# A transformer layer on one core, rewritten with features on partitions: stationary weights, projections as a stage of their own, q and k through DRAM

## The chip, the cores and the metric

One core of one Trainium2 chip. The metric is device microseconds of the one launch, the median of the timed runs. What the host does before the launch (laying inputs out) and after it is outside the metric.

## The reference

For each of 8 batch rows x is 1024 tokens by 512 features, float32:

```python
sa, ca, ga, sb, cb, gb = (silu(c) @ wmod).reshape(8, 6, 1, 512)   # ga, gb: magnitude at least 0.25, sign kept
h = layernorm(x) * (1 + ca) + sa
q, k, v = h @ wq, h @ wk, h @ wv                                  # 4 heads of 128; rotary turn on the first 64 of q and k
p = softmax(causal(q @ k.T / 128))
x = x + ga * ((p @ v) @ wo)
h = layernorm(x) * (1 + cb) + sb
x = x + gb * (relu(h @ W1 + b1) @ W2 + b2)                        # 2048 hidden units
```

## The kernel before, in words

Every product is made from a high and a low part of each operand, as three matmuls (high by high, high by low, low by high) in the type fp32r: `three` (L526 in attention, L1175 in ffn). So each operand must be split: ScalarE copies the high part out of PSUM, VectorE subtracts it for the low part.

There are three stages. `prepare` (L141) makes the six modulation rows, stores them in a DRAM table and splits the projection weights. `attention` (L303) runs over 8 batch rows of 32 steps (4 heads by 8 token tiles of 128), written by `batch_rows` (L124) as a first row, a loop over the middle rows, a last row and a tail. `ffn` (L1009) runs over 16 groups of 512 tokens.

A step of attention on TensorE (`body`, which calls the functions below) holds, in this order: `scores` of this head and tile (L553), one or two chunks of `transpose_probs` and `attend` of the probabilities of the head being finished, a token tile's layer norm turned by 4 transposes (`turn_ln`, L622), `project` of the next head's q, k and v for a tile (12 matmuls with h as the stationary operand and 384 columns of weights moving, L528 to L530), and `turn`, which turns q and k of the tile before by two transposes (L550, L551), since they come out with tokens on partitions and are needed with features on them. Rows b - 1 get their output product (`output`, 12 matmuls of 512 columns) in the steps of `WO_STEP`. The softmax of a step (VectorE's maximum L838, ScalarE's exponential L738, VectorE's reciprocal L843, GpSimd's normalising L956 and L962) and the splitting of the turned probabilities (L718, L832) go on meanwhile, and `project` stands between `transpose_probs` and the `attend` that needs them.

VectorE also does the layer norm (L860 to L874), the rotary turn (L800 to L808) and the gate (L889), GpSimd the residual (L978).

In ffn a group is 16 blocks of `up` (12 matmuls, W1 stationary, 512 tokens moving) and `down` (12 matmuls, the activated block stationary, 512 columns of W2 moving), with four token tiles of the next group's layer norm turned (`turn`, L1187) at blocks 7, 9, 11 and 13.

SyncE issues every transfer, in the order in which its program stands.

Of the kernel before, what the change touches and what calls it, by code (L numbers as in the profile page):

```python
# [14 lines left out]
P = 128  # L30
# [8 lines left out]
QKV = 3 * DH  # L39
# [3 lines left out]
STEPS = H * NT  # L43
CHUNKS = NT + NT // 2
GT = 4
GROUPS = NT // GT

SA, CA, GA, SB, CB, GB, B2G = range(7)
WO_STEP = [1, 2, 4, 5, 7, 8, 10, 11]
WO_TAIL = [1, 2, 3, 4, 5, 6, 7, 8]  # L50


LN_STEP = [17, 19, 21, 23, 25, 26, 28, 30]
TAIL_STEPS = 10
X_EARLY = 2
W1_PIECE = 1024
W1_STAGES = KB * T // W1_PIECE

W1_LOAD = {"last": [24, 24, 24, 24, 27, 29, 31], "tail": [2]}
W1_SPLIT = {"last": [25, 27, 29, 31], "tail": [1, 3, 5, 7]}  # L60


def p_column(i):

    return P * (i * (i + 1) // 2)


def chunks_of(i):


    return [2 * i, 2 * i + 1] if i < NT // 2 else [NT // 2 + i]


class Step:


    def __init__(self, b, k, kind):
        self.b, self.k, self.kind = b, k, kind
        self.h, self.i = divmod(k, NT)
        self.n = b * STEPS + k  # L80
        self.scores = kind != "tail"
        self.project = self.has_project(k)

        self.natural = (kind not in ("first", "tail")) if k == 0 else self.has_project(k - 1)
        self.turn = kind != "tail" if k < 2 else self.has_project(k - 2)

        wo_step = {"first": [], "tail": WO_TAIL}.get(kind, WO_STEP)
        self.out = [j for j, s in enumerate(wo_step) if s == k]
        self.gate = [j for j, s in enumerate(wo_step) if s + 1 == k]

    def has_project(self, k):
        return self.kind in ("first", "middle") or (self.kind == "last" and k < STEPS - NT)

    def has_chunk(self, s):

        if s < NT:
            return not (self.kind == "first" and self.h == 0 or self.kind == "tail" and self.h > 0)
        return self.kind != "tail"

    def chunk_count(self, s):  # L100

        return self.b * (H * CHUNKS) + self.h * CHUNKS + s + 1 - NT

    def chunk(self, s):

        if s < 0:
            return 0, GT - 1, (self.h + 1) % 2
        if s < NT:
            return 1, s, (self.h + 1) % 2
        return 0, s - NT, self.h % 2  # L110

    def w1_pieces(self, schedule):

        before = 0 if self.kind == "last" else len(schedule["last"])
        return [before + m for m, k in enumerate(schedule.get(self.kind, [])) if k == self.k]

    def ln(self, step):


        known = self.kind in ("first", "middle") and self.k - step in LN_STEP  # L120
        return LN_STEP.index(self.k - step) if known else None


def batch_rows(engine, body):  # L124

    body(0, "first", STEPS)
    with engine.Fori(1, B - 1) as b:
        body(b, "middle", STEPS)
    body(B - 1, "last", STEPS)
    body(B, "tail", TAIL_STEPS)  # L130


def wait_alone(engine, semaphore, value, passed, at_least):


    value = value if isinstance(value, int) else engine.to_reg(value)
    engine.wait_ge(passed, at_least)
    engine.wait_ge(semaphore, value)


def prepare(nc, t, mod_table, w):  # L141

    with ExitStack() as ctx:
        def sb(name, shape, dt=F32):
            return ctx.enter_context(nc.sbuf_tensor(name, shape, dt))
# [33 lines left out]

        finish = [GA, GB, CA, SA, CB, SB]  # L180

        block = ctx.enter_context(nc.Block())

        def parts(j, kb):

# [1306 lines left out]
```

## Time and profile before

| | |
|---|---|
| timed runs | 2914.53, 2916.13, 2916.22 us; median 2916.13 |
| span of the profiled execution | 2914.3 us (first to last instruction) |
| median less that span | 1.8 us |
| TensorE busy / weight loads busy | 97% / 84% |
| VectorE, ScalarE, GpSimd busy | 51%, 39%, 25% |
| DMA | 121 MB, 42 GB/s on average |
| mean granted TensorE clock | 0.990 |

The profile gives the span of one execution and no separate device time for it; the difference of the median to the span is in the table. A matmul's own duration contains the way of its result through the array, so TensorE's time for a stream of matmuls is read from the distance between starts, and "busy" is no measure of what they cost.

### The profile page before, as it was taken

Reading aid. Unit: us, or ns where it says so; the run is one execution under the profiler, and the core shown is the slowest. Engines: PE = TensorE matmul, PEld = TensorE weight load, DVE = VectorE, ACT = ScalarE, POOL = GpSimd, SP = SyncE. Lnnn points to the kernel's source line nnn. Section 1 sums busy time; section 2 is a strip of 40 time slices with the busy share of each in tenths; the row PEclk is TensorE's granted clock in tenths of the full one; section 3 lists DMA queues with packets and bytes.
Section 4 is the critical chain, followed back from the end, with each engine's and each line's share of the span. In section 5 each row is a group of like instructions: output and inputs, shape, how many; then the busy total and the mean of one; then the engine's idle time right before and its main releaser. Section 6 shows DMA issues by size and latency. Waiting matters only on the chain.

```text
span 2914.3 us, 44230 instructions
## 1 busy us (share of the span) xinstructions
PE 2839.9 (97%) x14768; PEld 2436.8 (84%) x14768; DVE 1484.8 (51%) x3874; ACT 1143.2 (39%) x2725; POOL 736.5 (25%) x685
## 2 busy tenths in 40 slices
PE   6999999999999999999879999999999999999999
PEld 3898989889898988999658888888888888888887
DVE  5696877868677686866542323223232223232221
ACT  2565555545555554555422222222222222222222
POOL 2333333333333333333621111111111111111110
PEclk8999999999999999999979999999999999999999
DMA  6001111020111101101231000110001100001000
GB/s 193 25 29 46 41 38 54 25 69 23 45 44 34 59 27 48 44 30 40 95 109 40 13 32 29 34 40 34 11 29 34 40 34 26 15 33 40 33 15 15
DMA packets 71166, 121.42 MB, mean 42 GB/s; under 512 B 11512, under 2 KB 17912, under 8 KB 70920
## 3 DMA queue, kind: packets, MB, share of 16 engines
q1 hardware_dynamic: 70928, 118.27, 12.5%
q8 instruction: 146, 2.39, 0.3%
q14 instruction: 92, 0.75, 0.1%
HBM read 84.58 MB, written 33.67 MB: 41 GB/s over the span
## 4 chain that ended last, share of the span: by engine, by line
PE 49%; DVE 1%; DMA 0%; issue 0%; SPq 0%; ACT 0%; DVEq 0%
PE a_ps L1176 8%; PE a_ps L1178 8%; PE a_ps L1177 8%; PE z_ps L1178 8%; PE z_ps L1177 8%; PE z_ps L1176 8%; PE ln_ps L1187 1%; DMA x_group<-x 0%; DVE x_normed L1301 0%; DVE x_normed L1305 0%; DVE h2T_lo L1311 0%; DVE z_gated L1332 0%; DVE stats L1290 0%; SPq L1125 0%; DVE x_group L1369 0%
## 5 line engine op out<-in xcount | busy, mean ns | idle before, releaser
L1317 DVE TENSOR_TENSOR aT_lo<-relu,aT_hi 128x512 fp32r<-128x512 f32 x256 | 190.1, 743 | 910.2 <-ACT aT_hi L1250 910.2
L1249 ACT ACTIVATE relu<-a_ps,b_cols 128x512 f32<-128x512 f32 x256 | 176.6, 690 | 939.5 <-PE a_ps L1178 939.5
L962 POOL TENSOR_SCALAR probs<-probs,inv_sum 128x128 f32<-128x128 f32 (+2 forms) x192 | 301.3, 1569 | 514.9 <-DVE inv_sum L843 514.9
L1176 PE MATMUL a_ps<-h2T_hi,w_hi 128*128 128x512 f32 x1024 | 406.3, 397 | 1.4 <-DVE h2T_lo L1311 1.4
L1178 PE MATMUL a_ps<-h2T_hi,w_lo 128*128 128x512 f32 x1024 | 400.5, 391 | 0.0
L1177 PE MATMUL a_ps<-h2T_lo,w_hi 128*128 128x512 f32 x1024 | 400.1, 391 | 0.0
L1178 PE MATMUL z_ps<-w_hi,aT_lo 128*128 128x512 f32 x1024 | 398.8, 389 | 0.0
L1176 PE MATMUL z_ps<-w_hi,aT_hi 128*128 128x512 f32 x1024 | 398.7, 389 | 0.0
L1177 PE MATMUL z_ps<-w_lo,aT_hi 128*128 128x512 f32 x1024 | 398.7, 389 | 0.0
L528 PE MATMUL qkv_ps<-wqkv_hi,hT_hi 128*128 128x384 f32 x1024 | 366.9, 358 | 1.1 <-ACT qkv_natural L684 0.8
L530 PE MATMUL qkv_ps<-wqkv_hi,hT_lo 128*128 128x384 f32 x1024 | 346.9, 339 | 0.0
L529 PE MATMUL qkv_ps<-wqkv_lo,hT_hi 128*128 128x384 f32 x1024 | 345.7, 338 | 0.0
L718 ACT ACTIVATE pT_hi<-pT_ps 128x512 fp32r<-128x512 f32 (+3 forms) x384 | 189.8, 494 | 266.0 <-PE pT_ps L586 265.7
L838 DVE TENSOR_REDUCE neg_max<-scores_ps 128x1 f32<-128x128 f32 (+7 forms) x256 | 192.3, 751 | 117.0 <-PE scores_ps L566 102.8
L832 DVE TENSOR_TENSOR pT_lo<-pT_ps,pT_hi 128x512 fp32r<-128x512 f32 (+3 forms) x384 | 211.8, 551 | 52.3 <-ACT pT_hi L718 49.3
L1176 PEld LDWEIGHTS a_ps<-h2T_hi,w_hi 128*128 128x128 f32 x1024 | 193.2, 189 | 40.9 <-DVE h2T_lo L1311 1.8
L1178 PEld LDWEIGHTS a_ps<-h2T_hi,w_lo 128*128 128x128 f32 x1024 | 192.9, 188 | 41.1
L1178 PEld LDWEIGHTS z_ps<-w_hi,aT_lo 128*128 128x128 f32 x1024 | 192.3, 188 | 39.9
L1176 PEld LDWEIGHTS z_ps<-w_hi,aT_hi 128*128 128x128 f32 x1024 | 192.2, 188 | 39.9
L1177 PEld LDWEIGHTS z_ps<-w_lo,aT_hi 128*128 128x128 f32 x1024 | 192.3, 188 | 39.8
L1177 PEld LDWEIGHTS a_ps<-h2T_lo,w_hi 128*128 128x128 f32 x1024 | 193.3, 189 | 38.5
L684 ACT ACTIVATE qkv_natural<-qkv_ps 128x384 f32<-128x384 f32 x256 | 125.8, 491 | 201.3 <-PE qkv_ps L530 192.0
(119 smaller groups left out, 5440.0 us busy)
## 6 DMA issues: line engine op xcount, KB each, us to landing
x_res<-in_x SPq DMA_DIRECT2D x60, 256.0 KB, 2.7
x_ln<-in_x SPq DMA_DIRECT2D x60, 256.0 KB, 2.7
x<-x_res SPq DMA_DIRECT2D x60, 256.0 KB, 2.1
x_group<-x SPq DMA_DIRECT2D x15, 1024.0 KB, 5.4
out<-x_group SPq DMA_DIRECT2D x15, 1024.0 KB, 4.6
wmod_stage<-in_wmod SPq DMA_DIRECT2D x8, 768.0 KB, 10.6
w_stage<-in_W SPq DMA_DIRECT2D x8, 512.0 KB, 4.2
x_group<-in_W SPq DMA_DIRECT2D x8, 512.0 KB, 3.9
```

The source lines that it names most:

```text
L528: pe.matmul(out, a_hi, b_hi, start=start, stop=False)
L529: pe.matmul(out, a_hi, b_lo, start=False, stop=False)
L530: return pe.matmul(out, a_lo, b_hi, start=False, stop=stop)
L718: act.activation(pT_hi[:, s % 2, c0:], pT_ps[s % 2][:, c0:], ACT.Copy).then_inc(pT_hi_done, 1)
L832: dve.tensor_tensor(pT_lo[:, s % 2, c0:], pT_ps[s % 2][:, c0:], pT_hi[:, s % 2, c0:].bitcast(F32), ALU.subtract).then_inc(pT_lo_done, 1)
L838: dve.tensor_reduce(neg_max[:, i:i + 1], s_ps[:, 0:(i + 1) * P], AX.X, ALU.max, negate=True).then_inc(max_done, 1)
L962: pool.tensor_scalar(p, p, inv_sum[:, i:i + 1], None, ALU.mult).then_inc(probs_done, 1)
L1176: pe.matmul(out_ps, a_hi, b_hi, start=start, stop=False)
L1177: pe.matmul(out_ps, a_hi, b_lo, start=False, stop=False)
L1178: return pe.matmul(out_ps, a_lo, b_hi, start=False, stop=stop)
L1249: act.activation(relu[:, i % 2, :], a_ps[i % 2][:], ACT.Relu, bias=b1_cols[:, i:i + 1])
L1317: dve.tensor_tensor(aT_lo[:, i % 2, :], relu[:, i % 2, :], aT_hi[:, i % 2, :].bitcast(F32), ALU.subtract).then_inc(a_lo_done, 1)
```

## The change

The whole program is written anew. The host hands in x a second time, transposed (`xT`), the projection weights with their columns grouped by kind (the even halves of the rotary part of all heads, the odd halves, the rest) and W1 in blocks, and it transposes the result.

Modulation becomes columns (`mod`, features on partitions) instead of rows in DRAM. A projection stage runs first over 16 chunks of 512 tokens: the layer norm of a chunk is taken from the natural x on VectorE, its mean and inverse deviation go to DRAM as 4-byte pieces, come back broadcast over the partitions, and are applied to xT (VectorE `centre`, GpSimd `scale`, ScalarE `normalised`, VectorE `hT_low`). Then 12 blocks follow (E even, O odd, S rest, for q and k; V), each 12 matmuls of 512 columns, in a ring of 4 PSUM banks. For E, O and S the weights are stationary, so q and k come out turned; for V h is stationary. VectorE makes the rotary products out of PSUM, GpSimd adds them, both parts are stored in DRAM through rings of 6 and 3 buffers.

The attention stage runs over 32 heads of 12 slots, nothing projected in it. A head's q, k and v are loaded from DRAM. In a slot TensorE turns a chunk of probabilities, does one tile's scores (in 8 of 12 slots) or an output product of the row before (2 slots of 12, 64 in all), and attends the chunk turned a slot earlier. The first scores lie in the last projection chunk. ffn has both products with weights stationary; its layer norm sums over partitions by 4 matmuls a group with a matrix of 1/512, and its variance goes through DRAM to columns, back as inverse deviation, broadcast. The loops are written out.

Cut to its core:

```diff
-            def project(b, h, i, kbs):
...
-            def turn(n, i):
-                pe.wait_ge(rotated, n + 1)
-                if not (isinstance(n, int) and n == 0):
-                    pe.wait_ge(qk_lo_done, n)
-                pe.transpose(turn_ps[:, 0:P], nat[:, i % 2, 0:DH], ident[:])
...
-            def turn_ln(b, i):
...
+BLOCKS = [("E", 0), ("O", 0), ("V", 0), ("S", 0), ("S", 1), ("V", 1),
+          ("E", 1), ("O", 1), ("V", 2), ("S", 2), ("S", 3), ("V", 3)]
+QK_STAGES, V_STAGES, RES = 6, 3, 3
+SCORE_SLOT = [-2, -1, 1, 2, 4, 5, 7, 8]
+LAG = 9
+LAST_SLOT = SLOTS * HEADS + LAG - 1
+SUM_AT, MEAN_AT, CENTER_AT, SQUARE_AT, VAR_AT, ROW_AT = 4, 5, 6, 7, 8, 9
+OUTPUT_AT = [(0, 3), (0, 6), (1, 0), (1, 3), (2, 0), (2, 3), (3, 0), (3, 3)]
+OUTPUT_EARLY = [(0, 2), (0, 4), (0, 6), (1, 0), (1, 2), (1, 4), (1, 6), (2, 0)]
+OUTPUT_LAST = [(0, 2), (0, 4), (0, 6), (0, 8)]
...
+            def store_stats(n):
+                sp.wait_ge(rstd_done, n + 1)
+                for i in range(TILES):
+                    sp.dma_start(stat_d[n, :, i, :].rearrange("s p -> p s"), mv[:, n % 2, i, :],
+                                 allow_slow_non_contiguous=True).then_inc(stat_out, 16)
+            def load_stats(n):
+                sp.wait_ge(stat_out, 16 * TILES * (n + 1))
+                if n >= 2:
+                    sp.wait_ge(scaled, KB * (n - 1))
+                sp.dma_start(mr[:, n % 2].rearrange("p s t -> p (s t)"),
+                             stat_d[n].rearrange("s i p -> (s i p)").partition_broadcast(P)).then_inc(mr_in[n % 2], 16)
...
+            def variance_to_columns(f):
+                sp.wait_ge(row_done, f + 1)
+                sp.dma_start(var_d[f].rearrange("(a t) -> a t", a=1), tmp(f)["row"][:]).then_inc(row_out, 16)
+                sp.wait_ge(row_out, 16 * (f + 1))
+                if f > 0:
+                    sp.wait_ge(cols_out, 16 * f)
+                sp.dma_start(var_cols[:], var_d[f].rearrange("(p j) -> p j", p=P)).then_inc(cols_in, 16)
+            def deviation_to_rows(f):
+                sp.wait_ge(rstd2_done, f + 1)
+                sp.dma_start(rstd_d[f].rearrange("(p j) -> p j", p=P), var_cols[:]).then_inc(cols_out, 16)
+                sp.wait_ge(cols_out, 16 * (f + 1))
+                sp.dma_start(tmp(f)["s1"][:], rstd_d[f].partition_broadcast(P)).then_inc(rstd_rows_in, 16)
...
+            def project(n, s):
+                kind, j = BLOCKS[s]
+                index = n * len(BLOCKS) + s
+                hi, lo = hT_hi[n % 2], hT_lo[n % 2]
+                if s == 0:
+                    pe.wait_ge(hT_lo_done, KB * (n + 1))
+                    if n == 0:
+                        pe.wait_ge(weights_lo, 2)
+                if n == 0 and s == 2:
+                    pe.wait_ge(weights_lo_pool, 1)
+                if index >= 4:
+                    m, s4 = divmod(index - 4, len(BLOCKS))
+                    kind4, j4 = BLOCKS[s4]
+                    if kind4 == "V":
+                        pe.wait_ge(v_lo_done, m * TILES + j4 + 1)
+                    elif kind4 == "S":
+                        pe.wait_ge(skip_lo_done, m * 4 + j4 + 1)
+                    else:
+                        pe.wait_ge(products_done, m * 2 + j4 + 1)
+                for kb in range(KB):
+                    if kind == "V":
+                        cols = slice(j * P, (j + 1) * P)
+                        ins = three(pe, ring[index % 4], hi[:, kb, cols], lo[:, kb, cols], wv_hi[:, kb, :], wv_lo[:, kb, :],
+                                    kb == 0, kb == KB - 1)
+                    else:
+                        w = WEIGHT_COLUMN[kind, j]
+                        cols = slice(w * P, (w + 1) * P)
+                        ins = three(pe, ring[index % 4], wqk_hi[:, kb, cols], wqk_lo[:, kb, cols], hi[:, kb, :], lo[:, kb, :],
+                                    kb == 0, kb == KB - 1)
+                ins.then_inc(block_done, 1)
...
+            def statistics(f, out, made, done):
+                pe.wait_ge(made, f + 1)
+                pe.matmul(out, mean_of[:], tmp(f)["hi"][:], start=True, stop=False)
+                pe.matmul(out, mean_of[:], tmp(f)["lo"][:], start=False, stop=True).then_inc(done, 1)
...
+            for n in range(CHUNKS):
+                for s in range(len(BLOCKS)):
+                    project(n, s)
+                    if n == CHUNKS - 1:
+                        filler(s - 4)
+                    if n in (2, 5) and s == 1:
+                        turn_modulation(1 if n == 2 else 2)
+                if n in (1, 4):
+                    modulation(1 if n == 1 else 2)
...
+            for slot in range(8, LAST_SLOT + 1):
+                c = slot - LAG
+                if c + 1 < SLOTS * HEADS:
+                    turn_probs(c + 1)
+                filler(slot)
+                if c >= 0:
+                    attend(c)
+                if slot == LAST_SLOT - 10:
+                    pe.wait_ge(exp_done, NT * HEADS)
+                    statistics(0, mean_ps, sum_lo, mean_done)
+                if slot == LAST_SLOT - 4:
+                    statistics(0, var_ps, square_lo, var_done)
...
+            def slot_work(slot):
+                c = slot - LAG
+                if 0 <= c + 1 < SLOTS * HEADS:
+                    turned_high(c + 1)
+                found = scores_at(slot - 1)
+                if found:
+                    exps(*found)
+                if c >= 0:
+                    attended_high(c)
...
+            def inverse(g, i):
+                dve.wait_ge(exp_done, g * NT + i + 1)
+                if g > 1 and i == 0:
+                    dve.wait_ge(norm_done, NT * (g - 1))
+                dve.reciprocal(inv_sum[:, g % 2, i:i + 1], row_sum[:, g % 2, i:i + 1]).then_inc(inv_done, 1)
+                if i == NT - 1:
+                    dve.wait_ge(inv_done, NT * (g + 1))
+                    p = probs[:, p_column(i):p_column(i) + CW]
+                    dve.tensor_scalar(p, p, inv_sum[:, g % 2, i:i + 1], None, ALU.mult).then_inc(last_norm_done, 1)
...
+            def slot_work(slot):
+                c = slot - LAG
+                if 0 <= c + 1 < SLOTS * HEADS:
+                    turned_low(c + 1)
+                found = scores_at(slot)
+                if found:
+                    maxima(*found)
+                found = scores_at(slot - 1)
+                if found:
+                    inverse(*found)
+                unit = output_at(slot)
+                if unit:
+                    residual(*unit)
+                if c >= 0:
+                    attended_low(c)
...
+            for n in range(CHUNKS):
+                for s in range(len(BLOCKS)):
+                    block_low(n, s)
+                    if n + 2 < CHUNKS and s < 4:
+                        statistics(n + 2, s)
+                    if n + 1 < CHUNKS and 4 <= s <= 7:
+                        centre(n + 1, s - 4)
+                    if n + 1 < CHUNKS and 7 <= s <= 10:
+                        hT_low(n + 1, s - 7)
+                    if n in (2, 5) and s == 3:
+                        modulation(1 if n == 2 else 2)
...
+            def scale(n, kb):
+                pool.wait_ge(centred, n * KB + kb + 1)
+                x = xt[:, n % 2, kb, :]
+                pool.tensor_tensor(x, x, mr[:, n % 2, 1, :], ALU.mult).then_inc(scaled, 1)
+            def rotate(n, j):
+                pool.wait_ge(products_done, n * 2 + j + 1)
+                if n > 0 or j > 0:
+                    pool.wait_ge(rot_lo_done, n * 4 + 2 * j)
+                pool.tensor_tensor(rot[:, 0, :], products[:, 0, :], products[:, 2, :], ALU.subtract).then_inc(rotated_done, 1)
+                pool.tensor_tensor(rot[:, 1, :], products[:, 1, :], products[:, 3, :], ALU.add).then_inc(rotated_done, 1)
...
+            for n in range(CHUNKS):
+                for s in range(len(BLOCKS)):
+                    if s == 2:
+                        rotate(n, 0)
+                    if s == 3:
+                        rotated_low(n, 0)
+                    if s == 4 and n + 2 < CHUNKS:
+                        deviation(n + 2)
+                    if n + 1 < CHUNKS and 4 <= s <= 7:
+                        scale(n + 1, s - 4)
+                    if s == 8:
+                        rotate(n, 1)
+                    if s == 9:
+                        rotated_low(n, 1)
+                    if n == CHUNKS - 1:
...
+        "x": x, "xT": x.transpose(0, 2, 1), "wo": given["L0_attn_wo"], "W1": w1, "W2": given["L0_ffn_W2"],
```

## Rows read from the trace of the kernel before

**Rows 1.** The page, its busy line
```profile
PE 2839.9 (97%) x14768; PEld 2436.8 (84%) x14768; DVE 1484.8 (51%) x3874; ACT 1143.2 (39%) x2725; POOL 736.5 (25%) x685
```

**Rows 2.** Windows: stretch, its length, busy (instructions) by engine, clock, DMA share, GB/s
```profile
604.00:790.00 186.00, 184.95 (x1112) 167.03 (x1111) 137.05 (x428) 100.13 (x282) 67.39 (x55) 1.00 0.14 45
```

**Rows 3.** Waits of PE, 100 to 1440, the longest: us in total, times, longest
```profile
PE scores_ps L528 <- DVE kT_lo L819: 4.8, 4, 1.4
```

**Rows 4.** Timeline of SyncE's queue (start, duration): once a row, once a group
```profile
303.26 0.35 SPq L468 DMA_DIRECT2D row_ga<-mod_table  x1
...
1169.05 0.35 SPq L468 DMA_DIRECT2D row_ga<-mod_table  x1
...
2473.42 0.41 SPq L1135 DMA_DIRECT2D out<-x_group  x1
...
2829.16 0.39 SPq L1135 DMA_DIRECT2D out<-x_group  x1
```

**Rows 5.** Timeline of PE in ffn: ten matmuls of 512 columns apart
```profile
2501.09 0.39 PE L1178 MATMUL a_ps<-h2T_hi,w_lo 128*128 128x512 f32 x1
...
2503.36 0.39 PE L1176 MATMUL z_ps<-w_hi,aT_hi 128*128 128x512 f32 x1
```

**Rows 6.** Timeline of PE in a middle row's step
```profile
627.98 0.34 PE L528 MATMUL qkv_ps<-wqkv_hi,hT_hi 128*128 128x384 f32 x1
...
629.05 0.27 PE L550 MATMUL turn_ps<-ident,qkv_natural 128*128 128x128 f32 x1
629.16 0.27 PE L551 MATMUL turn_ps<-ident,qkv_natural 128*128 128x128 f32 x1
629.27 0.60 PE L586 MATMUL pT_ps<-ident,probs 128*128 128x128 f32 x4
629.63 0.48 PE L528 MATMUL o_ps<-pT_hi,v_hi 128*128 128x512 f32 x1
```

**Rows 7.** Timeline of PE: first projection, last of attention, first two pieces of ffn
```profile
50.05 0.67 PE L528 MATMUL qkv_ps<-wqkv_hi,hT_hi 128*128 128x384 f32 x1
...
1455.72 0.39 PE L530 MATMUL qkv_ps<-wo_hi,qT_lo 128*128 128x512 f32 x1
...
1470.87 1.12 PE L1187 MATMUL ln_ps<-ident,x_normed 128*128 128x128 f32 x4 [14.76 <-DVE x_normed L1305]
...
1483.18 0.79 PE L1176 MATMUL a_ps<-h2T_hi,w_hi 128*128 128x512 f32 x1 [1.41 <-DVE h2T_lo L1311]
```

**Rows 8.** Groups by shape: busy, mean ns, idle before
```profile
L832 DVE TENSOR_TENSOR pT_lo<-pT_ps,pT_hi 128x512 fp32r<-128x512 f32 x192 | 131.9, 687 | 49.3 <-ACT pT_hi L718 46.3
L838 DVE TENSOR_REDUCE neg_max<-scores_ps 128x1 f32<-128x1024 f32 x32 | 39.1, 1223 | 33.7 <-PE scores_ps L566 33.7
L718 ACT ACTIVATE pT_hi<-pT_ps 128x512 fp32r<-128x512 f32 x192 | 115.6, 602 | 113.0 <-PE pT_ps L586 112.7
L738 ACT ACTIVATE probs<-scores_ps,neg_max 128x1024 f32<-128x1024 f32 x32 | 35.6, 1114 | 16.9 <-DVE neg_max L838 16.9
L962 POOL TENSOR_SCALAR probs<-probs,inv_sum 128x896 f32<-128x896 f32 x32 | 80.9, 2528 | 66.6 <-DVE inv_sum L843 66.6
L1388 POOL TENSOR_TENSOR x_group<-x_group,row_b2g 128x512 f32<-128x512 f32 x64 | 83.1, 1300 | 325.8 <-DVE x_normed L1305 325.8
```

**Rows 9.** Windows, columns as in rows 2: DMA at work
```profile
12.00:16.00 4.00, 4.00 (x8) 0.78 (x7) 0.00 (x0) 0.00 (x0) 0.00 (x0) 1.00 1.03 429
24.00:28.00 4.00, 4.00 (x11) 0.90 (x10) 0.50 (x1) 1.16 (x3) 0.00 (x0) 1.00 1.21 290
...
47.00:51.00 4.00, 2.11 (x9) 1.74 (x9) 3.83 (x8) 1.17 (x2) 2.31 (x4) 0.50 0.95 347
...
1464.00:1470.00 6.00, 0.00 (x0) 0.00 (x0) 1.70 (x4) 0.00 (x0) 1.27 (x3) 0.50 0.90 209
```

**Rows 10.** DMA issues: size, median us to landing
```profile
c_cols<-in_c SPq DMA_DIRECT2D x4, 4.0 KB, 3.3
```

**Rows 11.** One line's instructions: shortest, median, longest in ns
```profile
L800 DVE TENSOR_TENSOR by_cos<-qkv_natural,cos x256: 276/282/3281, 56.4 to 1394.0; 128x128 f32<-128x128 f32 x128
```

More of the change, by code:

```diff
@@ L38 @@
 HALF = ROT // 2
-QKV = 3 * DH
 EPS = 1e-5
@@ L63, in p_column @@
+NORM_AT = [11, 12, 13, 14]
+W_PIECES = IB // 2
+W1_AT, W2_AT = [1, 2, 3, 4], [0, 2, 5, 6, 7, 8, 9]
+KIB = 1024
+PLACE = {
+    "wqk_hi": 3, "wqk_lo": 19, "wv_hi": 35, "wv_lo": 43, "hT1": 51, "hT0": 67,
+    "xt": 83, "xn": 99, "mr": 115, "cos": 123, "sin": 127, "products": 131, "rotated": 139,
[5 rows of a table added]
+}
 def p_column(i):
     return P * (i * (i + 1) // 2)
[L68 to L121, printed above, removed]
@@ L124, in batch_rows, with chunk_of @@
[L124 to L141, printed above, removed]
-    with ExitStack() as ctx:
-        def sb(name, shape, dt=F32):
-            return ctx.enter_context(nc.sbuf_tensor(name, shape, dt))
+def chunk_of(c):
+    g, k = divmod(c, SLOTS)
+    return (g, 0, k) if k < 4 else (g, 1, k - 4)
@@ new lines, in scores_at, with output_at @@
+def scores_at(slot):
+    for g in (slot // SLOTS, slot // SLOTS + 1):
+        if 0 <= g < HEADS and slot - g * SLOTS in SCORE_SLOT:
+            return g, SCORE_SLOT.index(slot - g * SLOTS)
+    return None
+OUTPUT_AT = [(0, 3), (0, 6), (1, 0), (1, 3), (2, 0), (2, 3), (3, 0), (3, 3)]
+OUTPUT_EARLY = [(0, 2), (0, 4), (0, 6), (1, 0), (1, 2), (1, 4), (1, 6), (2, 0)]
+OUTPUT_LAST = [(0, 2), (0, 4), (0, 6), (0, 8)]
+def output_at(slot):
+    g, k = divmod(slot, SLOTS)
+    b, h = divmod(g, H)
+    where = {B - 1: OUTPUT_EARLY, B: OUTPUT_LAST}.get(b, OUTPUT_AT)
+    if b == 0 or (h, k) not in where:
+        return None
+    return 8 * (b - 1) + where.index((h, k)), 0 if k == 0 else 1
@@ new lines, in outputs_before, with filler @@
+            def outputs_before(slot):
+                return sum(output_at(s) is not None for s in range(slot))
+            def filler(slot):
+                found = scores_at(slot)
+                if found:
+                    scores(*found)
+                unit = output_at(slot)
+                if unit:
+                    g, at = divmod(slot, SLOTS)
+                    groups = 2 * (g - 1) + 1 if unit[1] == 1 else 2 * (g - 1)
+                    output(unit[0], {"bank": unit[1], "groups": groups, "units": unit[0]})
@@ new lines, in _ @@
+            dve.wait_ge(silu_steps, 1)
+            dve.reciprocal(e_cols[:], e_cols[:]).then_inc(silu_steps, 1)
+            dve.wait_ge(silu_steps, 2)
+            dve.tensor_tensor(silu[:], c_cols[:], e_cols[:], ALU.mult).then_inc(silu_done, 1)
+            for i in range(TILES):
+                statistics(0, i)
+            modulation(0)
+            for kb in range(KB):
+                centre(0, kb)
+            weights_low(0)
+            weights_low(1)
+            for kb in range(KB):
+                hT_low(0, kb)
```

2098 lines of the change are left out of this document (1008 added, 1090 removed), and 5 rows, old and new, of the table PLACE.

## The prediction

> **What bounds the kernel now.** Start with the page's busy line [rows 1]: PE 97%, no other engine above 51%. That is a hint only, since a matmul's record is longer than its place in the stream (0.39 us against the 0.227 us found below). The waits settle it. From 100 to 1440 us PE has six kinds of wait, 15.8 us together, the longest 4.8 us [rows 3]. So an engine other than PE sets nothing there, and time is what PE's instructions take. Next, SyncE's timeline gives the beat: one batch row of attention is (1169.05 - 303.26)/5 = 173.2 us, one ffn group (2829.16 - 2473.42)/4 = 88.9 us [rows 4]. PE's timeline gives the price of each form by the distance of starts. 512 columns: (2503.36 - 2501.09)/10 = 0.227 us [rows 5]. 384 columns: (629.05 - 627.98)/6 = 0.178 us. A float32 transpose: 0.11 us (629.05, 629.16, 629.27) [rows 6]. The beats check this: 384 x 0.227 + 16 x 0.11 = 88.9 us for a group, exactly.
>
> Three edges are idle or slow. Projections start at 50.05 us; between the last attention matmul (1455.95 us) and ffn's first (1483.18 us) 27 us pass, with transposes only [rows 7].
>
> **What PE loses and gains.** A batch row of 173.2 us holds 384 projection matmuls (68.4 us), 64 q/k transposes (7.0) and 32 of the layer norm (3.5). What is left, scores, probabilities, attending, output, is 94.3 us a row, 754 us in all. The change leaves it as it is: same matmuls, same widths.
> - q/k transposes: 512 x 0.11 = 56 us gone, since weights are stationary and q, k come out turned.
> - Layer-norm transposes: 512 x 0.11 = 56 us gone, half in each half of the layer. ffn pays 64 matmuls for its sums over partitions, 64 x 0.227 = 15 us back.
> - Projections: 3072 x 0.178 = 547 us become 2304 x 0.227 = 523 us, 24 us less for the same number of columns.
> - Two thirds of the modulation come into the stage: 16 wide matmuls and their transposes, 5 us more (they lay before 50 us, beside loads).
>
> On PE's path this is 116 us less. The rows say that wider matmuls are cheaper per column. The Trainium skill ("TensorE: Matmul & The Clock Gate", Back-to-back issue gap) gives N/2.4 + 2.5 ns for a warm matmul, 162.5 and 215.8 ns here. By it the wider form would save 2 us, not 24, and the sum would come out 22 us later; both measured distances are longer than the page's, so the rows are taken.
>
> **The start.** Modulation rows no longer go through DRAM before everything. About 7.3 MB must land ahead of the first projection (x twice, a third of wmod, all weights); at 429 GB/s [rows 9] that is 17 us from about 5 us on. Then the first chunk's mean and deviation make two dependent transfers of some 3 us (four small ones landed in 3.3 us [rows 10]), then centre (0.7), GpSimd's scale 4 x 1.3 [rows 8], ScalarE 1.3, and VectorE's weight splitting and low parts, 8 us. First projection at 37 us, not 50. It starts at half clock like the one before (0.67 us for its first matmul [rows 7]), 3 us.
>
> **The projection stage** is 16 chunks of 12 x 12 x 0.227 = 32.7 us. Per chunk VectorE has 28 operations of 128x512 at 0.69 [rows 8] to 0.75 us, some 20.5 us; ScalarE 12.5; GpSimd 12 at 1.3 to 1.5 us and one deviation, 18. All fit. What hides them is the ring of 4 banks, 3 blocks or 8.2 us for each. If that cover fails PE waits. Tightest is the chunk's end: `hT_low` of the last part comes after the low part of block 11 of 12, about 1.1 us before the next chunk needs it, while GpSimd works on the second rotation. I take 0.5 us per chunk, 8 us; bounds 0 and 2 us (0 to 32). On SyncE `store_stats` waits for GpSimd's deviation with three stores behind it, and `load_stats` some 3 us for the landing; the rings of 6 and 3 stages give them over 8 us: nothing, and if one stage were late, 2.7 us per chunk.
>
> Transfers: 8 + 4 stores of 512 KB, two loads of 1 MB, one of 512 KB, 8.9 MB a chunk or 272 GB/s. The trace shows 429, 347, 290 (512-byte runs) and 209 GB/s (four small x1 loads with weights behind them) [rows 9]. Nearest are the x tiles in 2 KB runs, 347 GB/s, so PE still bounds. At 209 it would not (below).
>
> **The attention stage** loses its filler. Projections no longer lie between turning a chunk and attending it, and turning, high and low part take 0.6 + 0.60 + 0.69 = 1.9 us [rows 6, 8]. Per head PE has 23.6 us; VectorE about 18.8 (12 low parts, 8 maxima, 2 gates, 2 outputs), ScalarE 14.6, GpSimd 12.8. One engine still leads, but slots are uneven. Slots 8 to 11 of a head hold 5.3 us of PE and 5.5 of VectorE. Walk them: the 1024-wide scores end 1.9 us into slot 8, the maximum takes 1.22, the finished head's low part 0.69, the next chunk's low part 0.55, with the hops 4.8 us. PE has work until 3.9 us: 0.9 us stall. Exponential (1.11 + 0.2), VectorE's half of the normalising and the next low part end near 6.2 us against PE's 5.9: 0.3 us. Another 0.3 us falls in slot 0 where no output stands. 1.5 us a head, 48 us. Bounds: 0.1 us a head (3 us, the slack the row's beat holds now over its parts), and 5.5 us (the 1.9 us chain bare in two more slots). GpSimd must finish tile 6's normalising, 2.53 us [rows 8], started 3.4 us into slot 8, before slot 12: 0.6 us to spare. Loads are 4.2 MB a head, 170 GB/s with 512-byte runs for v, under the 290 shown.
>
> **Turn to ffn.** Its first layer norm runs beside the last outputs (4 of them after the last slot, 11 us); four dependent transfers, GpSimd's scaling and the low parts, about 20 us from slot 390 on, end with them. I take 5 us instead of 27, bounds 0 and 20. W2's first piece is loaded only after the last output: 3 us. **ffn**: (384 + 4) x 0.227 = 88.1 us a group, 1408 us. The variance's way through DRAM has 10.9 us in blocks 9 to 11 and, behind that, 3 us before PE waits; nothing, or 1 us a group. Tail 6 us as now (one 1 MB store for four small ones adds nothing that can be told).
>
> **The sum**, for this execution: 37 + 3 + 523 + 5 + 8 + 754 + 48 + 5 + 3 + 1408 + 6 = 2800 us, against 2914.3 now (50 + 1406 + 27 + 1425 + 6). The median of the runs lies 1.8 us above the span, so 2802.
>
> **Rivals.**
> 1. *VectorE and GpSimd get in each other's way at the chunk's end.* `by_cos` (two operands in SBUF) takes 282 ns and once 3281 [rows 11]. In 186 us VectorE was busy for 137 and GpSimd for 67 [rows 2], so they do overlap for 18 us at least and most forms do not stretch. Centre and `hT_low` have both operands in SBUF; all else of VectorE in this stage and nearly all in attention reads PSUM. If each last `hT_low` waits for a GpSimd operation, 2 us per chunk in place of 0.5: +24, and 8 in ffn, 2834 us. The Trainium skill ("SBUF — State Buffer", Who interferes with whom) says that a VectorE instruction with two SBUF inputs and a GpSimd instruction that reads SBUF exclude each other. The trace agrees in that one long `by_cos`.
> 2. *The softmax chain shows more than I found*: 4.2 us a head, 2888 us. For it: no filler. Against: the walk, and the few waits on the low part now.
> 3. *The slots cover all*: 0.1 us a head and no loss at the chunk, 2802 - 45 - 8 = 2749 us, near 2755 with a cost at the edges.
> 4. *Slower: the projection stage becomes the DMA's.* Place: the stores of q, k, v. At the 209 GB/s of [rows 9] a chunk takes 42.6 us, 9.9 more; 16 of them, 2960 us. It decides above 115/16 = 7.2 us, a chunk of 39.9 us, below 223 GB/s. For it: reads and writes of DRAM mixed, which no row shows at length. Against: 347 GB/s for such tiles.
>
> That the change does not do as said could only be in the transposes coming back elsewhere; there are none but those of the probabilities.
>
> **Chances.** Forecast (2770 to 2840) 0.50, rival 1 0.10, rival 2 0.14, rival 3 0.14, rival 4 0.08, rivals 1 and 2 together (2920) 0.04, half of it within 0.2% of now and half slower. So faster 0.88, within 0.2% (what a measurement can tell from no change) 0.02, slower 0.10. The range takes in the forecast, rivals 1 to 3: 2755 to 2895; outside stay rival 4, the sum of 1 and 2, and the tails, under 0.2.
>
> **What would show it.** Right: PE records drop by 1024 transposes and 768 projections; first projection near 37 us; chunks 33 us apart; heads 25 us apart with PE's waits on the low part and maxima around 1.5 us a head; groups 88.1 us; ffn's first matmul within 5 us of the last output. Wrong: chunks of 35 us or more (on a store's landing: rival 4; on `hT_low`: rival 1), heads above 27 us (rival 2), a 512-column distance other than 0.227 with weights stationary, or PE's clock dropping in attention.

## The result and the profile after

The kernel after took 2893.8 us (median of four runs, 2890.2 to 2895.8), the kernel before 2915.9 beside it: ratio 0.992, 95% interval 0.991 to 0.994. That is 22 us less, where the forecast had 114. The sign is as forecast and the time lies inside the range, but most of the gain is missing.

The page of the kernel after: busy line, then in 40 slices of 72 us TensorE, its granted clock, the DMA engines and what they moved, then packets and the queue.

```profile
span 2893.6 us, 33944 instructions
PE 2753.2 (95%) x13064; PEld 2260.7 (78%) x13064; DVE 1317.7 (46%) x2204; ACT 1057.3 (37%) x1997; POOL 938.5 (32%) x691
...
PE   3899988799999999999989999999999999999999
...
PEclk7999999899999999999999999999999999999999
DMA  5999989977766666667440001011010110010100
GB/s 169 255 260 219 229 241 246 265 213 220 177 172 174 173 171 171 173 171 177 130 150 33 17 20 33 30 33 33 4 34 30 33 33 20 18 33 30 33 19 15
DMA packets 216609, 337.03 MB, mean 116 GB/s; under 512 B 40304, under 2 KB 106096, under 8 KB 208256
```

TensorE is short of 9 tenths in slices 6 to 8, inside the projection stage (it ends in the tenth). In slices 2 to 8 the DMA engines are busy 8 to 9 tenths, yet move only 219 to 265 GB/s. In slices 14 and 15 they move 171 to 173 at 6 tenths. Busy engines that move little are the first hint.

TensorE's waits over the whole span (total, times, longest), then ScalarE's that has to do with a landing:

```profile
PE banks L280 <- DVE hT_lo L1037: 83.2, 13, 29.8
PE banks L280 <- DVE pT_lo L1088: 21.9, 44, 4.0
...
PE banks L280 <- DVE h2T_lo L1166: 11.6, 1, 11.6
```

```profile
ACT qk_stage L814 <- DMA qk_rows<-qk_stage: 75.4, 18, 12.7
```

So the missing time is `hT_lo`: once at the start (29.8) and then at twelve chunk ends (53.4). `pT_lo`, the softmax chain in which rival 2 put its price, is 22 us for a forecast of 48. ScalarE's wait tells why `hT_lo` is late: it stands in front of the chunk's last blocks until a q/k store has landed and freed its stage, and VectorE's low parts come behind it.

SyncE's queue in one chunk (start, duration; 1.90 us x4 is four issues):

```profile
231.83 1.90 SPq L316 DMA_DIRECT2D ln_stats<-mean_rstd  x4
233.78 2.11 SPq L333 DMA_DIRECT2D qk_rows<-qk_stage  x3
245.50 0.34 SPq L323 DMA_DIRECT2D mean_rstd_rows<-ln_stats  x1
```

L323 waits for nothing but the landing of L316's four small stores (the other wait was long satisfied): 245.50 - 231.83 = 13.7 us, where the forecast had some 3. Over nine chunks it is 12.0 to 16.3. Three 512 KB stores were issued right behind them. The DMA view of that chunk, 218.83 to 255.57, in 40 slices of 0.92 us:

```profile
DMA  9999899899993003399499994269949999999999
GB/s 406 399 419 281 230 332 276 326 408 390 404 386 129 22 0 2 2 161 29 7 13 9 16 20 13 11 65 140 190 56 203 210 357 430 363 363 435 415 421 395
```

From the 19th slice to the 26th (235.4 to 242.7 us) 7 to 29 GB/s move, in five of the eight with the engines busy 9 tenths. The statistics go out as single 4-byte values, 1024 a chunk in four stores of 128 x 2. Their packets themselves are soon through: from 231 to 235 us the trace has 1089 packets under 512 bytes. From 235 to 245 us it has three, and few others:

```profile
DMA packets 246, 0.51 MB, mean 51 GB/s; under 512 B 3, under 2 KB 3, under 8 KB 245
```

So what keeps the engines busy in these ten us is not the small packets, but the 1.5 MB of q and k behind them, which hardly move. Full rate is back at 248 us.

The second chunk's statistics show the same landing with nothing else in the queue. SyncE's queue, then the DMA view from 60.5 to 73 us in slices of 0.31 us:

```profile
60.93 1.90 SPq L316 DMA_DIRECT2D ln_stats<-mean_rstd  x4
72.11 0.33 SPq L323 DMA_DIRECT2D mean_rstd_rows<-ln_stats  x1
DMA  0000403404000000000000000000007000000000
GB/s 0 0 0 0 3 1 3 3 0 3 0 0 0 0 0 0 0 0 0 0 0 0 0 0 0 0 0 0 0 0 52 0 0 0 0 0 0 0 0 0
DMA packets 1089, 0.02 MB, mean 2 GB/s; under 512 B 1088, under 2 KB 1088, under 8 KB 1088
```

By 64 us all 1088 small packets are through and the engines stand idle (the one later packet is of another queue), yet the load that waits for their landing is issued only at 72.11, 11.2 us after the first store. What the landing waits for in the 8 us between is in no view.

The stage in windows, ten chunks from one load of x to the tenth after it (length, busy times, clock, DMA share, GB/s):

```profile
141.75:522.73 380.98, 351.44 (x1481) 281.35 (x1480) 211.70 (x331) 127.30 (x202) 180.04 (x140) 0.96 0.91 238
```

A chunk takes 38.1 us, for a forecast of 33.2. Every chunk is counted by this beat below; two of the ten also hold a piece of the modulation.

**Measured against the sum**, for the span: first projection 56.25 (forecast 37), +19; from there to the last output 1409.1 (3 + 523 + 5 + 8 + 754 + 48 = 1341), +68; to ffn's first matmul 11.6 (5), +7; the rest 1416.7 (1417), 0. Together 94, and 2800 + 94 is the span.

### The profile page after: what moved, and what is told of

Same layout as the page of the kernel before. It is cut to its first block, busy times and chain, and to the rows that moved or that the text cites. A ratio compares the mean times of both kernels' runs of the same rounds, so it can differ in the third digit from the quotient of the medians.

```text
span 2893.6 us, 33944 instructions
## 1 busy us (share of the span) xinstructions
PE 2753.2 (95%) x13064; PEld 2260.7 (78%) x13064; DVE 1317.7 (46%) x2204; ACT 1057.3 (37%) x1997; POOL 938.5 (32%) x691
## 2 busy tenths in 40 slices
DMA packets 216609, 337.03 MB, mean 116 GB/s; under 512 B 40304, under 2 KB 106096, under 8 KB 208256
## 4 chain that ended last, share of the span: by engine, by line
PE 82%; DMA 7%; DVE 6%; SPq 2%; POOL 2%; ACT 1%; issue 1%; ACTq 0%; DVEq 0%
PE banks L280 26%; PE banks L282 25%; PE banks L281 25%; DMA qk_rows<-qk_stage 5%; PE banks L641 4%; DVE hT_lo L1037 1%; DVE neg_max L1071 1%; SPq L316 1%; POOL qk_stage L1287 1%; DVE pT_lo L1088 1%; DMA ln_stats<-mean_rstd 1%; DVE oT_lo L1098 1%; PE banks L624 1%; DVE qk_stage L1060 1%; POOL mean_rstd L1269 1%
## 5 line engine op out<-in xcount | busy, mean ns | idle before, releaser
L1293 POOL TENSOR_SCALAR probs<-probs,inv_sum 128x512 f32<-128x512 f32 (+6 forms) x256 | 400.9, 1574 | 359.6 <-DVE inv_sum L1078 356.2
L280 PE MATMUL banks<-h2T_hi,w_hi 128*128 128x512 f32 x1024 | 399.4, 390 | 11.6 <-DVE h2T_lo L1166 11.6
L282 PE MATMUL banks<-h2T_hi,w_lo 128*128 128x512 f32 x1024 | 399.6, 390 | 0.0
L281 PE MATMUL banks<-h2T_lo,w_hi 128*128 128x512 f32 x1024 | 399.6, 390 | 0.0
L282 PE MATMUL banks<-aT_hi,w_lo 128*128 128x512 f32 x1024 | 398.5, 389 | 0.0
L280 PE MATMUL banks<-aT_hi,w_hi 128*128 128x512 f32 x1024 | 398.3, 389 | 0.0
L281 PE MATMUL banks<-aT_lo,w_hi 128*128 128x512 f32 x1024 | 398.3, 389 | 0.0
L280 PE MATMUL banks<-hT_hi,wqk_hi 128*128 128x512 f32 x512 | 210.7, 412 | 83.2 <-DVE hT_lo L1037 83.2
L1088 DVE TENSOR_TENSOR pT_lo<-banks,pT_hi 128x512 fp32r<-128x512 f32 (+3 forms) x384 | 213.4, 556 | 137.4 <-ACT pT_hi L840 136.9
L281 PE MATMUL banks<-hT_lo,wqk_hi 128*128 128x512 f32 x512 | 207.7, 406 | 0.0
```

Of the source, the lines that this page charges most:

```text
L280: pe.matmul(out, a_hi, b_hi, start=start, stop=False)
L281: pe.matmul(out, a_hi, b_lo, start=False, stop=False)
L282: return pe.matmul(out, a_lo, b_hi, start=False, stop=stop)
L1088: dve.tensor_tensor(pT_lo[:, c % 2, c0:], pT_ps[c % 2][:, c0:], pT_hi[:, c % 2, c0:].bitcast(F32), ALU.subtract).then_inc(pT_lo_done, 1)
L1293: pool.tensor_scalar(p, p, inv_sum[:, g % 2, i:i + 1], None, ALU.mult).then_inc(norm_done, 1)
```

## The experiments

Theory A at first: the 4-byte packets hold all DMA engines for some 12 us of each chunk, in front of the q/k stores. (The packet counts above speak against the holding; the place in front of the q/k stores is what the runs test.) Rival B: the stage is bound by the bytes it moves, as rival 4 of the prediction had it. Each beat below is the mean of ten chunks, from the sixth load of x to the sixteenth, as above.

**Statistics in dense pieces.**

```diff
-                for i in range(TILES):
-                    sp.dma_start(stat_d[n, :, i, :].rearrange("s p -> p s"), mv[:, n % 2, i, :], ...
+                sp.dma_start(stat_d[n].rearrange("s i p -> (s i p)").rearrange("(p x) -> p x", p=P),
+                             mv[:, n % 2].rearrange("p i s -> p (i s)")).then_inc(stat_out, 16)
```

> Edit: each chunk's layer norm statistics (8 values of each partition) go to DRAM as one transfer of 32 bytes a partition in place of four transfers of single 4-byte values (128 packets for 1024); their order in DRAM is then wrong, so means and deviations are mixed up and every value after the first layer norm differs; all instructions on the engines stay. Theory A (the 4-byte packets hold all DMA engines for some 12 us of each chunk, in front of the q/k stores): the beat of a chunk falls from 38.1 us to 33 to 34.5, the wait of TensorE for hT_lo (83 us in all) falls to below 35 us, the first projection starts some 8 us sooner, and the time falls by 70 to 95 us, to 2800 to 2825. Rival B (the stage is bound by the 2 MB of stores and loads of a chunk at some 235 GB/s, whatever the statistics cost): beat 37 us or more, time no lower than 2870.

Measured: 2812.5 us, ratio to before 0.965 (0.963 to 0.966). Its windows and its queue:

```profile
118.23:460.73 342.50, 342.50 (x1494) 275.55 (x1493) 208.91 (x331) 129.71 (x202) 181.74 (x140) 1.00 0.75 267
```

```profile
311.75 0.34 SPq L315 DMA_DIRECT2D ln_stats<-mean_rstd  x1
312.13 2.11 SPq L332 DMA_DIRECT2D qk_rows<-qk_stage  x3
314.34 1.21 SPq L322 DMA_DIRECT2D mean_rstd_rows<-ln_stats  x1
```

The beat is 34.25 us, TensorE is busy throughout, `hT_lo` costs 24.1 us in all (21.7 of it at the start), the load of the statistics is issued 2.6 to 3.3 us after their store in these ten chunks, never having to wait for the landing, where it took 13.7; the first projection comes at 48.91. The same bytes now move at 267 GB/s with the engines busy 0.75. Rival B falls. (The 2 MB in the expectation are 8.9 MB a chunk.) Of the 3.85 us a chunk that went, TensorE's idle time was (380.98 - 351.44)/10 = 2.95 and its busy time 0.9: with the stalls its granted clock was 0.96, without them 1.00.

**Half the bytes.** Stores `qk_stage[:, index % QK_STAGES, 0]` and `v_stage[:, index % V_STAGES, 0]`, loads `[..., 0]` for both parts.

> Edit: only the high parts of q, k and v are stored (3 MB less of each 6 MB of a pair of chunks, 256 KB for 512 KB in each of 12 stores), and the loads of the heads read the high part twice; the low parts are computed and dropped, so scores and attention lose the low parts of q, k and v. The 4-byte statistics stores stay. Theory A: the 12 us in which the statistics' packets hold the engines stay, but the stores behind them are half as long; the beat falls only in part, to 34.5 to 36.5 us, time 2840 to 2875, and TensorE still waits at the chunks' ends for hT_lo. Rival B: with 3 MB less to move the stage is off its bound, beat at TensorE's 33 us, time 2810 or less.

Measured: 2849.0 us (one run), beat (487.05 - 134.12)/10 = 35.3 us, `hT_lo` 50.4 us. Half the stored bytes gone is worth less than making the small packets dense. A's numbers. (The 6 MB in the expectation are those of one chunk.)

**Statistics stored twice.** The same loop again, into a second tensor, with the waits doubled.

> Edit: each chunk's statistics are stored twice, the second time into another DRAM tensor with the same 4-byte transfers (2048 packets a chunk); nothing reads the second copy but the same wait covers both. Theory A: the DMA engines are held some 12 us longer in each chunk with stores; the slack is gone already, so the beat rises from 38.1 us by 8 to 12 us and the time to 3010 to 3090. Rival B (bytes bound): 4 KB more a chunk are nothing, beat 38 to 39 us, time below 2915.

Measured: 2982.9 us (one run), beat (604.41 - 167.49)/10 = 43.7 us, `hT_lo` 160.0 us in 15 waits.

```profile
309.35 1.90 SPq L317 DMA_DIRECT2D ln_stats<-mean_rstd  x4
311.29 2.00 SPq L320 DMA_DIRECT2D ln_stats_again<-mean_rstd  x4
313.34 2.11 SPq L337 DMA_DIRECT2D qk_rows<-qk_stage  x3
328.74 0.34 SPq L327 DMA_DIRECT2D mean_rstd_rows<-ln_stats  x1
```

B falls again, but A's size is off too: the second thousand packets adds 5.6 us to the beat, not 8 to 12, and the landing of both takes 19.4 us here, 17.1 to 19.9 over eight chunks. So the 12 us of the first thousand are not 12 us of packets, as their counts had shown: here the 2176 small packets are through by 316 us, and the landing comes 12 us later.

**One transfer for four**, the same 1024 values.

```diff
+                sp.dma_start(stat_d[n].rearrange("i s p -> p (i s)"), mv[:, n % 2].rearrange("p i s -> p (i s)"), ...
```

> Edit, with the computation whole: the 1024 4-byte values of a chunk's statistics go out as one transfer in place of four (the same packets; they are read back by two broadcast transfers for one). Theory A (the packets hold the engines): no change, beat 37.5 to 38.5 us, time within 0.4% of 2894. Rival D (the number of transfers, each with a fixed cost of some 2 to 3 us, is what costs): beat below 36 us, time below 2865.

Measured: 2863.0 us, ratio 0.982 (0.981 to 0.984). A's "no change" fell: beat 35.5 us, `hT_lo` 61.1.

```profile
341.90 0.37 SPq L315 DMA_DIRECT2D ln_stats<-mean_rstd  x1
342.31 2.17 SPq L333 DMA_DIRECT2D qk_rows<-qk_stage  x3
353.42 0.92 SPq L323 DMA_DIRECT2D mean_rstd_rows<-ln_stats  x2
```

The landing takes 11.5 us here (10.5 to 14.2 over ten chunks), and the three stores behind it are issued 1.5 us sooner. So both count: the small pieces (11 us in one transfer, 2.6 when dense), and their division into four transfers. Of the 3.85 us a chunk that the dense store gives, 2.6 come with this edit already, though the pieces stay. The edit also reads the rows back in two transfers; what that costs was not measured. How the rest divides between fixed parts and the packets was not settled.

**At the chunk's end.** The four stores behind the last store, their load in the next chunk.

> Edit, with the computation whole: the four 4-byte transfers stay as they are, but SyncE issues them behind the chunk's last store, and their load in the next chunk behind its second q/k store, in place of both in front of the third and fourth q/k store. Theory A1 (the place decides: the packets stand in front of the stores for which the ring of six stages waits): the beat falls to 33 to 35 us, and with the start still at 56 us the time is 2815 to 2850. Theory A2 (the total decides: 12 us of packets and 22 us of bytes fill the chunk wherever they stand): beat 36 to 38 us, time 2870 to 2895.

Measured: 2970.5 us, ratio 1.019 (1.017 to 1.021), beat 44.0 us. Neither theory: the edit brought a new wait. VectorE:

```profile
DVE xt L1033 <- DMA mean_rstd_rows<-ln_stats: 121.2, 10, 18.1
```

The load is now issued in the chunk that needs it, a third of the way in, and `centre` waits 12 us for it. The run says nothing of A1 or A2; it says what the lookahead of a whole chunk had been worth.

**Behind five stores instead of ahead of them.** The four small stores unchanged, with the lookahead kept.

```diff
                 store_v(n, 0)
-                if n + 2 < CHUNKS:
-                    store_stats(n + 2)
                 store_qk(n, "E", 0)
                 store_qk(n, "O", 0)
                 store_qk(n, "S", 0)
-                if n + 2 < CHUNKS:
-                    load_stats(n + 2)
                 store_qk(n, "S", 1)
                 store_v(n, 1)
+                if n + 2 < CHUNKS:
+                    store_stats(n + 2)
                 store_v(n, 2)
                 store_qk(n, "E", 1)
                 store_qk(n, "O", 1)
+                if n + 2 < CHUNKS:
+                    load_stats(n + 2)
```

> Edit, with the computation whole: the four 4-byte transfers stay as they are, and their load is still a chunk ahead of its use, but SyncE issues the transfers behind the chunk's second v store, some 4 us later, and the load ahead of the seventh q/k store (the places of the turned kernel). Theory A1 (what costs is the packets ahead of the third to fifth q/k stores, whose stages ScalarE waits for at the chunk's end): beat 33 to 35 us, time 2820 to 2855. Theory A2 (some 6 us of marginal time for 1024 packets, as doubling them showed, lies on the path wherever they stand): beat 36.5 to 38.5 us, time 2870 to 2900. The former kernel with the transfers at the chunk's end is no answer, as its load came late: VectorE waited 13.6 us a chunk for it.

Measured: 2833.3 us, ratio 0.972 (0.971 to 0.974).

```profile
132.94:471.84 338.90, 338.90 (x1488) 275.37 (x1488) 211.32 (x332) 129.37 (x202) 178.01 (x140) 1.00 0.87 270
```

```profile
319.05 3.51 SPq L333 DMA_DIRECT2D qk_rows<-qk_stage  x4
323.33 0.54 SPq L340 DMA_DIRECT2D v_rows<-v_stage  x1
323.91 3.55 SPq L316 DMA_DIRECT2D ln_stats<-mean_rstd  x4
331.49 0.33 SPq L340 DMA_DIRECT2D v_rows<-v_stage  x1
335.37 2.21 SPq L333 DMA_DIRECT2D qk_rows<-qk_stage  x2
338.01 0.33 SPq L323 DMA_DIRECT2D mean_rstd_rows<-ln_stats  x1
```

The beat is 33.9 us and TensorE never idles in these ten chunks, with the same packets and the DMA engines still busy 0.87. This is A1. Behind the small stores little still moves (0 to 10 GB/s from 328.2 to 332.2 us), but the stores of E0, O0 and S0 are now ahead of them. The stages of E0 and O0 are those that the chunk's last two q/k blocks need, since six stages serve eight blocks. (The expectation calls the stores concerned the third to fifth; they are the chunk's first three.) What cost the kernel after its 4 us a chunk is not that the engines are full, but that the slow transfer stood ahead of the transfers with the least slack.

Two things changed places here, and the run does not separate them. Ahead of the small stores SyncE also waits for GpSimd's deviation, 63.4 us in ten chunks of the kernel after, and that wait has gone behind the q/k stores as well: the first of them is issued 10.4 us after the load of x (319.05 - 308.66), where it was 14.95 (233.78 - 218.83). With the dense store the same wait (64.8 us in ten chunks, first q/k store after 14.6) costs TensorE nothing, so the wait alone is not the cause. How much of the 60 us is the place of the small stores and how much the earlier issue stays open.

**Turned statistics.** TensorE turns the 128 x 8 statistics, ScalarE copies them, and 8 pieces of 512 bytes go out, at the start ahead of two thirds of the weights.

```diff
+                pe.transpose(stat_ps[0:2 * TILES, 0:P], mv[:, n % 2].rearrange("p s i -> p (s i)"), ident[:]
+                             ).then_inc(stat_turned, 1)
...
+                act.activation(stat_rows[:, n % 2, :], stat_ps[0:2 * TILES, 0:P], ACT.Copy).then_inc(stat_copied, 1)
...
+                sp.dma_start(stat_d[n].rearrange("s i p -> (s i) p"), stat_rows[:, n % 2, :]).then_inc(stat_out, 16)
```

> Edit, with the computation whole: the statistics are turned by TensorE (one 128 to 8 transpose a chunk), copied by ScalarE and stored as 8 packets of 512 bytes; at the start they go out ahead of two thirds of the weight loads. Theory A: as the dense store, with a start that is sooner still: beat 33 to 34 us, first projection at 40 to 46 us for 56.25, time 2795 to 2820. Rival B: 2870 or more. Rival C (the VectorE and GpSimd subtractions at each chunk's end slow each other, L1037 at 1286 ns for 690): part of the wait for hT_lo stays, 0.5 to 2 us a chunk, and the beat is 34 to 35.5 us, time 2815 to 2840.

Measured: 2818.8 us, ratio 0.967 (0.966 to 0.968); beat 34.4, first projection 45.56. The start and the time are A's; the beat is just above A's 33 to 34 and inside C's 34 to 35.5, since two of the ten chunks hold a piece of the modulation. What speaks against rival C as a cost of the stage is the waits: `hT_low` still takes 1225 ns (1286 in the kernel after), and of all chunk ends only one has a wait, of 3.8 us.

**The turn to ffn.** In the kernel after, SyncE's queue at the turn:

```profile
1454.35 0.43 SPq L395 DMA_DIRECT2D x1T<-x_res  x1
1458.03 0.33 SPq L389 DMA_DIRECT2D x_res<-in_xT  x1
1458.41 0.43 SPq L432 DMA_DIRECT2D ln_rstd<-ln_var_columns  x1
1461.18 0.32 SPq L434 DMA_DIRECT2D tmp_s<-ln_rstd  x1
```

GpSimd had the deviation at 1454.5. The residual load (L389) waits 3.7 us until its slot's store, issued just before, has landed, and the deviation stands behind it.

```diff
-            load_res(8 * B - 2)
             deviation_to_rows(0)
+            load_res(8 * B - 2)
```

> Edit, on top of the kernel with turned statistics, with the computation whole: at the turn to the ffn SyncE issues the store and the load of the first group's deviation ahead of a residual load that waits 3.7 us for its slot's store to land. Theory E (the wait for h2T_lo at the turn, 11.0 us, ends with this chain): the deviation's store is issued some 3.6 us sooner, the wait falls to 7 to 8.5 us, time 2 to 4 us below the turned kernel's 2818.8. Rival F (the chain is held by something else, or the residual load is then late): wait unchanged or the last outputs wait, no gain or up to 3 us lost.

Measured: 2815.9 us, 0.9657 (0.9644 to 0.9670); the wait for `h2T_lo` went from 11.0 to 8.4 us. That is theory E, at the small end of what it gave for the wait. The medians differ by 2.9 us, but the intervals (0.966 to 0.968 before this edit) overlap, so that the time is shorter is not shown by itself.

Next, on top of it: `w1_low(3)` behind the four `bias(0, m)` on GpSimd, and `h2T_low(0, m - 2)` behind `affine(0, m)` on VectorE.

> Edit, on top of the former, with the computation whole: GpSimd's 2.5 us subtraction of a W1 piece, which runs beside VectorE's last two scale-and-shift operations, goes behind the four bias operations, and VectorE starts on the low parts of h2 before its last two scale-and-shift operations. Theory G (VectorE's operations of 1.7 us for 0.7 are slowed by GpSimd beside them, and two engines in turn leave gaps): wait for h2T_lo down by another 1 to 2.5 us, time 1 to 2.5 us below. Rival: the scale operations of 1.3 us on GpSimd set the pace, less than 0.5 us.

Measured: 2812.8 us, 0.9649 (0.9636 to 0.9662), wait 7.0 us. The wait moved by 1.4 us as expected; the medians by 3 us, within what the intervals leave open.

**The start.**

```diff
             weights_low(0)
-            weights_low(1)
             for kb in range(KB):
                 hT_low(0, kb)
+            weights_low(1)
```

> Edit, on top of the turned kernel with both changes at the turn, with the computation whole: at the start VectorE makes the low part of the k weights (3.3 us) behind the low parts of the first chunk's normalised rows, and TensorE waits for it only ahead of the first block that reads it. Theory H (the first projection, at 44.84, hangs on VectorE's row of work): first projection at 41.3 to 42, time 2 to 3.5 us below 2812.8. Rival I (the work is late next: VectorE is then 3 us behind in the first chunk and TensorE's four banks run full): no gain, a wait of 1 to 3 us in the first chunk. Rival J (the low parts of the rows then meet GpSimd's 4.9 us subtraction of the v weights for longer or shorter): L1064 of the first chunk other than 1.7 us each.

Measured: 2808.7 us, 0.9638 (0.9624 to 0.9651). The first projection comes at 38.38, 6.5 us sooner and not 3. The median is 4.1 us lower, with intervals that overlap. Rival I isn't seen. Rival J is the other half. VectorE at the start, now:

```profile
31.50 3.35 DVE L1015 SCALAR_TENSOR_TENSOR wqk_lo<-weight_stage,wqk_hi 128x2048 fp32r<-128x2048 f32 x1
34.77 3.55 DVE L1066 TENSOR_TENSOR hT_lo<-xt,hT_hi 128x512 fp32r<-128x512 f32 x4
38.25 2.28 DVE L1015 SCALAR_TENSOR_TENSOR wqk_lo<-weight_stage,wqk_hi 128x2048 fp32r<-128x2048 f32 x1
```

and the same operations in the kernel after, with GpSimd's subtraction beside them:

```profile
42.87 6.62 DVE L986 SCALAR_TENSOR_TENSOR wqk_lo<-weight_stage,wqk_hi 128x2048 fp32r<-128x2048 f32 x2
...
49.41 6.78 DVE L1037 TENSOR_TENSOR hT_lo<-xt,hT_hi 128x512 fp32r<-128x512 f32 x4
50.73 4.92 POOL L1340 TENSOR_TENSOR wv_lo<-weight_stage,wv_hi 128x2048 fp32r<-128x2048 f32 x1 [3.39 <-ACT wv_hi L774]
```

Four low parts take 3.55 us without it and 6.78 with it. It is not that each is slower: three of the four take 0.68 us in both kernels, and in the kernel after the fourth, begun at 51.2 us, takes 4.98 us and ends half a us after GpSimd's subtraction (56.2 and 55.65 us).

## Why the prediction was wrong

- **The failed step** is the sentence on SyncE: "`load_stats` some 3 us for the landing; the rings of 6 and 3 stages give them over 8 us: nothing, and if one stage were late, 2.7 us per chunk." The landing takes 12.0 to 16.3 us, more than the 8 us of cover, and the cover's end is where the prediction itself had found the chunk tightest. Made dense, it takes at most 2.6 to 3.3 us and the kernel 81 us less than the one after (0.965 against 0.992 of before): nearly all of the missing 92.
- Where the 3 us came from: four small transfers that landed in 3.3 us [rows 10]. They were loads of 4 KB in an idle queue. The step counted bytes (4 KB against 8.9 MB) and issues, and took a store's landing from a load's. Counting the pieces would not have been enough: those loads gather single 4-byte values too (L193 of the kernel before), some four thousand packets in the first 6 us, and they still landed in 3.3 us, where 1024 such values stored into an idle queue took 11.2:

```profile
DMA packets 3987, 0.06 MB, mean 10 GB/s; under 512 B 3980, under 2 KB 3980, under 8 KB 3987
```

- So small pieces were slow here as stores to DRAM and not as loads from it; no run tried the two directions side by side. The Trainium skill has the rule that speaks against this part of the change ("DMA: Bandwidth & Descriptors", Rules for kernel authors): a last dimension that isn't contiguous becomes one descriptor per element, and should be made contiguous. The trace agrees on the count: 40304 packets under 512 bytes in the kernel after, 25200 with the dense store.
- **Rival 4** had the place (the stores of q and k, the DMA engines full) and not the cause. It asked what rate the bytes would reach, and the rate was bad, 238 GB/s, but as a consequence: 267 to 270 was to be had once the packets were dense or elsewhere. "Wrong: chunks of 35 us or more (on a store's landing: rival 4; on `hT_low`: rival 1)" would have named two rivals at once, as TensorE's row shows `hT_lo` and ScalarE's the landing. Neither was it.
- **Rival 1**'s mechanism is real and its place was wrong. `hT_low` takes 1214 to 1286 ns on average with and without the stall, hidden in the stage; at the start and at the turn it is bare.
- **The start**, 19 us over: 7.3 by the small stores (48.91 when dense), 3.4 more with the turned statistics ahead of the weights (45.56), 6.5 by VectorE's order and GpSimd beside it (44.84 to 38.38, for the 37 forecast). "VectorE's weight splitting and low parts, 8 us" took 13.4.
- **Modulation**, 5 us forecast: in the kernel with dense statistics a chunk with a piece of it takes 40.7 us and one without 32.65 (224.20 - 191.55), so 8 us for each of two pieces. The term was mis-sized by 11. It had 16 matmuls for both pieces, 8 each, as the program writes them; the trace has 16 for each:

```profile
248.35 7.03 PE L561 MATMUL banks<-wmod,silu 128*8 128x512 f32 x16
```

- **Chunk ends**, 8 us forecast, cost nothing once the statistics were out of the way: 32.65 us a chunk, the bare 32.7.
- **Attention**: 24.4 us a head (4 heads 97.48, from v's loads at 764.08 and 861.56), for 25.1. TensorE's waits for `pT_lo` are 22 us for 48. In the kernel with dense statistics 1336.5 us pass from the first projection to the last output; less 16 chunks at 32.65, 16 for the modulation and 3 for the half clock, some 795 are left for attention's 802. Why the waits' 26 us are not all gained stays open.
- **Turn to ffn**: 11.6 us for 5. The four dependent transfers were seen, the residual load in the middle of them was not.
- **ffn**: 88.11 us a group for 88.1, and nothing added. Apart from the modulation, widths, counts and the 0.227 us a matmul held throughout.

With the dense statistics the same sum is off by 12 at the start, 7 at the turn, -5 for stage and attention (1336.5 for 1341) and 1 in ffn, which makes the 2815.3 us of its span out of 2800.

## What to carry to other kernels

Count the pieces of a store and the number of transfers, not only its bytes, and don't take the landing of a store from that of a load. Give a slow transfer a place in its queue: look up which transfer behind it has the least slack, and who waits for that one. A slow transfer that nobody waits for is still paid by whoever is issued behind it; moving it, and the wait in front of it, past five stores was worth 60 us here with not a packet less. When a queue's order is changed, check as well that a load keeps its distance to its use: the same transfers at the chunk's end made the kernel 77 us slower.

## What the runs showed of the hardware

- Stores of 4-byte pieces: 1024 in four transfers landed after 12.0 to 16.3 us, in one transfer after 10.5 to 14.2, 2048 in eight after 17.1 to 19.9, 128 pieces of 32 bytes within 2.6 to 3.3, all beside 512 KB stores. In an idle queue 1024 in four landed after 11.2 us, with their packets through in the first 3. Until the landing the engines were busy 9 tenths at mostly below 30 GB/s, and stores issued behind hardly moved. The Trainium skill ("DMA: Bandwidth & Descriptors", Queues, rings and completion order) says that on each engine descriptors are taken in the order of the ring; the moved stores agree in that 4 us a chunk came with the order, a wait of SyncE having moved along.
- VectorE and GpSimd, both on SBUF: a 128x512 subtraction of VectorE took 0.68 us, and 4.98 the one that GpSimd's subtraction of 4.92 us overlapped.
- Short stalls at the ends of chunks (3 us in 38) came with a granted clock of 0.96, and of 0.90 with longer ones in the doubled store (TensorE idle 80 of 437 us); without stalls it was 1.00.
